# Tail phase of a two-layer transformer kernel: a new order of the 30 slots, and VectorE alone splits the last layer's activations

## Chip, cores and metric

One core of one Trainium2 chip. The metric is the device time of one launch in microseconds (us); the time before is the median of three runs.

## What is computed

An input x of 16 sequences, 512 rows and 256 columns passes four residual steps. Each has the form `x = x + g * f(layernorm(x) * (1 + c) + s)`, where g, c and s are small vectors per sequence, made from a conditioning input. The four functions f are: softmax attention with 16 heads; a feed-forward pair of matrices with gelu, whose weights are first composed from low-rank pieces; causal linear attention; and at last one affine layer:

```
q = elu(h @ Wq) + 1 ; k = elu(h @ Wk) + 1 ; v = h @ Wv      # third step, 16 heads of 16
S_t = S_{t-1} + k_t v_t^T ; z_t = z_{t-1} + k_t
y_t = (q_t S_t) / (q_t . z_t + 1e-6) ; f = y @ W_proj
lilora = up_aux @ (lora_up @ (lora_down @ down_aux))          # fourth step
f = h @ W^T + b + h @ lilora^T
```

## The kernel before

One program has four phases, one behind the other with a barrier between: a setup with the softmax attention (`softmax_phase`), the feed-forward step (`ffn_phase`), and `tail_phase`, which does the third and the fourth step together. Only `tail_phase` and the class `Norm` that it uses are touched.

**Tiles.** One sequence ("element" b, of n = 16) is 4 row tiles of 128 partitions by 256 columns (`T` = 4). Activations that feed a large matmul stand transposed, as 2 tiles (`C` = 2, "part" 0 and 1) of 128 by 512. Products keep near fp32 accuracy by splitting each operand into a high and a low part (hi rounded to fp32r, lo = x - hi) and making three passes (`PASSES`).

**PSUM.** Eight banks: four hold scores (`st`), one the values (`pv`), and three (`gen`, 0 to 2) are shared by all other products. Before TensorE writes a shared bank, `bank_free` (L860) waits for the semaphore that `read` (L855) names: the last reader of that bank's last content.

**Order.** The table `PLAN` (L832) is written out by hand for one body. Each entry is (slot, what, part, offset of the element, shared bank). TensorE issues the entries in the order of the list. Every other engine walks through slots 0 to 29 (`SLOTS`) and at each asks `due` (L873) which steps of `ACT_STEPS`, `DVE_STEPS` or `POOL_STEPS` fall there: a step stands a fixed number of slots behind its TensorE entry. So a slot is no time: it only fixes the order in which each engine issues, and semaphores hold the rest together. `elements` runs body b for b = -1 to 17, with bodies 4 to 13 in a hardware loop. Body b works on element b's scores and values, on the normalisation, q, k, v of b + 1 (offset 1), on the projection of b - 1, and on the last layer of b - 2.

**Entries.** "scores" (part 0 to 3, a group of 4 heads): 32 small matmuls (L1181), then VectorE masks two banks with `tri` (L1092) and ScalarE copies the other two (L982), which GpSimd masks (L956, step "mask"). "values": 32 matmuls (L1207) that wait for both, then six (L1216, `before`) that add the states of earlier chunks and wait for `sums` (L1103). "nrm": transposes of the values (L1224), which ScalarE copied out of `pv` (L987), then VectorE divides (L1144, L1146, L1152). "aT": transposes of that (L1276); ScalarE writes the high part (L1030), VectorE the low (L1157). "o": projection (L1285), then VectorE multiplies with the gate (L1165) and GpSimd adds the residual (`add`, L938), which makes `x2`. "hT": transposes of the normalised next element (L229), ScalarE's affine (`modulate`, L236), VectorE's split into hi (L255) and lo (L257). "qk": part 0 and 2 are q, 1 and 3 are k (L1237), then `ex` on ScalarE (L999), `low` and the feature on VectorE (L1126, L1135, step "feat"); for k also two copies `km` on ScalarE (L1008). "v" (L1251, L1024), "kn" (L1244, L1014) and "kv" (L1192, with `sums` on VectorE) make the states. "hT2" and "out" are the last layer: "hT2" transposes the second normalisation's result, ScalarE applies the affine twice from the same bank, once in fp32 (L236) and once rounded (`modulate_hi`, L242), and VectorE subtracts (`lo`, L249); "out" is a bias matmul (L1265) and twelve others (L1270), then VectorE multiplies with the gate (L1119) and GpSimd adds `x2` (`add2`, L943). SyncE stores the result.

**Normalisations.** Each element has two. VectorE takes the statistics (L193, one for each row tile, in slots `STATISTICS` and `STATISTICS2`) and the variance (L202 to L205), GpSimd the inverse root (`rsqrt`, L209, L211), ScalarE normalises four row tiles (L223).

**Queues.** SyncE issues in each body: load of element b + 2, load of the residual and gate of b - 1, store of b - 2, each behind its semaphore.

Of the kernel before, what the change touches and what calls it, by code (L numbers as in the profile page):

```python
# [24 lines left out]
P = 128  # L25
# [131 lines left out]
class Norm:  # L157


    def __init__(self, m, x_in, consts, scale, shift, copies, name="ln", x=None):  # L160
        self.x_in, self.k, self.scale, self.shift = x_in, consts, scale, shift
        self.stream = x_in if isinstance(x_in, Stream) else None
        self.loads = self.stream is None and x is None
        self.x = self.stream.x if self.stream else m.sb(f"{name}_x", [P, T, D]) if self.loads else x
        self.stats = m.sb(f"{name}_stats", [P, T, 6])
        self.mv = m.sb(f"{name}_mv", [P, T, 2])
        self.veps = m.sb(f"{name}_veps", [P, T])
        self.rstd = m.sb(f"{name}_rstd", [P, T])
        self.nmr = m.sb(f"{name}_nmr", [P, T])
        self.minus_mean = m.sb(f"{name}_minus_mean", [P, T])  # L170
        self.n = m.sb(f"{name}_n", [P, T, D])
        self.h32 = m.sb(f"{name}_h32", [P, C, S])
        self.h = [[m.sb(f"{name}_h{i}_{part}", [P, C, S], F32R) for part in ("hi", "lo")] for i in range(copies)]
        self.s = {}
        for signal in ("x_loaded", "bn_done", "aggregating", "mv_done", "veps_done", "rstd_done", "nmr_done", "normed",
                     "hT_ready", "h32_done", "h_hi_done", "h_lo_done"):
            self.s[signal] = m.sem(f"{name}_{signal}")
# [6 lines left out]
    def rows(self, b, t):  # L184
        return self.x[:, ds(b, 1), t, :].rearrange("p o d -> p (o d)") if self.stream else self.x[:, t, :]

# [582 lines left out]
def tail_phase(nc, m, n, x_in, x_out, weights, norm, gates, consts, w_t, bias, low_rank, gates2, mods2):  # L769
# [43 lines left out]
    pick = m.sb("pick", [P, P], F32R)  # L813
    x2 = m.sb("x2", [P, T, D])
    gated2 = m.sb("gated2", [P, T, D])
    gate2 = m.sb("gate2", [P, n, D])
    norm2 = Norm(m, None, consts, *mods2, copies=1, name="ln2", x=x2)
    h2 = norm2.h[0]
# [12 lines left out]
    SLOTS = 30  # L831
    PLAN = [(0, "scores", 0, 0, None), (1, "nrm", 3, -1, 0), (1, "qk", 2, 0, 1), (2, "kv", 0, 0, 2), (3, "hT2", 0, -2, 0),  # L832
            (4, "values", 0, 0, None), (5, "hT2", 1, -2, 1), (5, "qk", 3, 0, 2), (6, "aT", 0, -1, 0), (6, "aT", 1, -1, 1),
            (7, "scores", 1, 0, None), (8, "nrm", 0, 0, 2), (9, "o", 0, -1, 0), (10, "hT", 0, 1, 1), (11, "hT", 1, 1, 2),
            (11, "out", 0, -2, 0), (12, "out", 1, -2, 1), (13, "values", 1, 0, None), (14, "o", 1, -1, 2),
            (15, "scores", 2, 0, None), (16, "kn", 1, 0, 0), (16, "nrm", 1, 0, 1), (17, "qk", 0, 1, 2), (18, "kv", 1, 0, 0),
            (20, "values", 2, 0, None), (23, "scores", 3, 0, None), (24, "nrm", 2, 0, 1), (24, "qk", 1, 1, 2),
            (25, "v", 0, 1, 0), (27, "values", 3, 0, None), (28, "v", 1, 1, 1), (29, "kn", 0, 1, 2)]
    STATISTICS = (0, 4, 5, 6)
    STATISTICS2 = (18, 18, 20, 20)  # L840

    ACT_STEPS = {"scores": (("copy", 1),), "values": (("oT", 2),), "hT": (("hT", 1),), "hT2": (("hT2", 1),), "v": (("v", 2),),
                 "aT": (("aT", 1),), "kn": (("kn", 1),), "qk": (("ex", 1), ("km", 4))}
    DVE_STEPS = {"scores": (("copy", 1),), "kv": (("sums", 1),), "hT": (("hT", 2),), "hT2": (("lo2", 3),), "nrm": (("nrm", 1),),
                 "aT": (("aT", 2),), "o": (("o", 2),), "out": (("out", 2),), "qk": (("feat", 2),)}
    POOL_STEPS = {"scores": (("mask", 2),)}

    def read(what, part, bb):

        sem, per = {"nrm": (s["on_done"], 4), "hT": (norm.s["h32_done"], C), "qk": (s["feat_done"], 4), "v": (s["v_done"], 2),  # L850
                    "aT": (s["aT_lo_done"], C), "o": (s["gated_done"], 2), "kn": (s["kn_done"], C),
                    "kv": (s["sums_done"], C), "hT2": (norm2.s["h_hi_done"], C), "out": (s["gated2_done"], 2)}[what]
        return sem, per * bb + part + 1
# [25 lines left out]
    with nc.Block() as block:  # L879
# [31 lines left out]
        def _(e):  # L911
# [21 lines left out]
            def add(b, i):  # L933

                rows = slice(2 * i, 2 * i + 2)
                e.wait_ge(s["gated_done"], 2 * b + i + 1)
                since(e, s["y_done"], 2 * (b - 1) + i + 1)
                e.tensor_tensor(x2[:, rows, :], xres[:, rows, :], gated[:, rows, :], ALU.add).then_inc(s["x_done"], 1)  # L938

            def add2(b, i):  # L940
                rows = slice(2 * i, 2 * i + 2)
                e.wait_ge(s["gated2_done"], 2 * b + i + 1)
                e.tensor_tensor(gated2[:, rows, :], gated2[:, rows, :], x2[:, rows, :], ALU.add).then_inc(s["y_done"], 1)  # L943

            def body(b):
                for slot_ in range(SLOTS):
                    if slot_ == 11 and valid(b + 2, n):
                        norm.rsqrt(e, b + 2)
                    if slot_ == 22 and valid(b - 1, n):
                        norm2.rsqrt(e, b - 1)  # L950
                    for step, g, bb, _ in due(POOL_STEPS, b, slot_):
                        for i in range(2):
# [4 lines left out]
                                            base=0, channel_multiplier=-1).then_inc(s["masked"], 1)  # L957
                    if slot_ in (14, 16) and valid(b - 2, n):
                        add2(b - 2, (slot_ - 14) // 2)
                    if slot_ in (15, 18) and valid(b - 1, n):  # L960
                        i = (slot_ - 15) // 3
                        if i == 0:
# [72 lines left out]
        def _(e):  # L1035
# [787 lines left out]
```

## Time and profile before

| | us |
|---|---|
| median of 3 runs | 2124.82 (2123.64 to 2127.17) |
| the profiled execution, its own time | 2128.23 |
| its span, first to last instruction | 2126.5 |
| tail phase, about | 1448 to 2126.5 |
| mean granted TensorE clock | 0.965 |

The span leaves 1.7 us around it. All rows are of the profiled execution, in us from the start of its span. In an idle entry such as `[1.40 <-DVE lin_sums L1103]` the engine stood idle for so long ahead of the instruction, until the named one was done.

### The profile page before, as it was taken

What the parts mean: (1) busy time and instruction counts of PE and PEld (TensorE: products, weight loads), DVE (VectorE), ACT (ScalarE), POOL (GpSimd) and SP (SyncE); (2) the same over time, 40 slices, a digit from 0 to 9 for tenths busy, and PEclk for the clock granted to TensorE, in tenths of its full rate; (3) what the DMA queues carried; (4) which work ended last, traced back from release to release, by engine and by line L of the source; (5) the groups of instructions that cost most, each with busy time, mean ns of one, the idle gap of its engine ahead of it and who ended that gap; (6) DMA issues with size and microseconds to landing.
All of it is one profiled execution on the core that took longest, in us unless ns stands there. A gap on an engine that the chain in (4) does not pass through costs nothing. (4 is left out here: it accounts for less than half of the span.)

```text
span 2126.5 us, 50311 instructions
## 1 busy us (share of the span) xinstructions
PE 1886.9 (89%) x16538; PEld 1526.7 (72%) x16538; DVE 1404.7 (66%) x4197; ACT 1066.2 (50%) x2001; POOL 539.0 (25%) x802
## 2 busy tenths in 40 slices
PE   5799999999999999949799999996988988988985
PEld 4567667676766676637789999994777777777774
DVE  4678778787877787725456666664666666666662
ACT  1366566566656665524433333333565565655642
POOL 2322222222322232210001111212223323233232
PEclk9899999999999999979999999997999999999996
DMA  2444444444444444249721111101211101001000
GB/s 101 86 86 97 92 93 96 89 96 93 96 89 94 93 96 84 54 102 200 179 78 40 58 41 39 39 31 38 86 34 56 42 32 64 32 32 64 23 34 33
DMA packets 76532, 154.87 MB, mean 73 GB/s; under 512 B 18829, under 2 KB 30566, under 8 KB 76134
## 3 DMA queue, kind: packets, MB, share of 16 engines
q1 hardware_dynamic: 74342, 152.63, 29.8%
q8 instruction: 67, 1.10, 0.2%
q10 hardware_dynamic: 2048, 0.53, 0.1%
q14 instruction: 75, 0.61, 0.1%
HBM read 77.00 MB, written 25.23 MB: 48 GB/s over the span
## 5 line engine op out<-in xcount | busy, mean ns | idle before, releaser
L582 DVE CUSTOM_DVE_ANT_0 soft_nat<-soft_nat,soft_neg_mask 128x512 f32<-128x512 f32 (+3 forms) x1024 | 478.9, 516 | 145.5 <-PE soft_nat L655 131.4
L509 ACT ACTIVATE soft_pT<-soft_st 128x512 f32<-128x512 f32 x640 | 375.2, 598 | 322.5 <-PE soft_st L670 320.6
L487 POOL TENSOR_SCALAR_AFFINE_SELECT soft_pT<-soft_pT 128x256 f32<-128x256 f32 (+1 forms) x384 | 177.2, 483 | 614.1 <-ACT soft_pT L509 574.6
L670 PE MATMUL soft_st<-soft_pack 97*128 97x512 f32 (+3 forms) x1024 | 291.8, 347 | 27.5 <-DMA soft_pack<-soft_mrow 25.3
L655 PE MATMUL soft_nat<-soft_pack 96*128 96x512 f32 (+3 forms) x1024 | 283.2, 338 | 14.2 <-DVE soft_mcol L582 7.6
L655 PEld LDWEIGHTS soft_nat<-soft_pack 96*128 96x128 f32 x1024 | 176.6, 194 | 60.3 <-issue 27.3
L670 PEld LDWEIGHTS soft_st<-soft_pack 97*128 97x128 f32 x1024 | 167.0, 192 | 51.5 <-DMA soft_pack<-soft_mrow 44.8
L1684 ACT ACTIVATE ffn_g<-ffn_up 128x512 f32<-128x512 f32 x128 | 76.7, 599 | 221.8 <-PE ffn_up L1731 220.9
L684 PE MATMUL soft_pv<-soft_pT,soft_vaug 128*32 128x512 f32 (+3 forms) x2048 | 167.8, 446 | 1.5 <-ACT soft_oT L524 1.5
L956 POOL TENSOR_SCALAR_AFFINE_SELECT lin_pT<-lin_pT 128x512 f32<-128x512 f32 x128 | 78.6, 635 | 304.8 <-ACT lin_pT L982 304.8
L1744 PE MATMUL ffn_down<-ffn_w_hi,ffn_g_lo 128*128 128x256 f32 x512 | 144.9, 283 | 0.0
L1744 PE MATMUL ffn_down<-ffn_w_lo,ffn_g_hi 128*128 128x256 f32 x512 | 144.8, 283 | 0.0
L582 DVE DVE_READ_ACCUMULATOR2_ANT soft_mcol<- 128x1 f32 x1024 | 144.4, 141 | 0.0
L1744 PE MATMUL ffn_down<-ffn_w_hi,ffn_g_hi 128*128 128x256 f32 x512 | 144.3, 282 | 0.0
L1092 DVE TENSOR_TENSOR lin_pT<-lin_st,lin_tri 128x512 f32<-128x512 f32 x128 | 82.3, 685 | 75.1 <-PE lin_st L1181 75.1
L684 PEld LDWEIGHTS soft_pv<-soft_pT,soft_vaug 128*32 128x32 f32 x2048 | 54.4, 110 | 103.8 <-issue 99.9
L1708 DVE CAST ffn_g_hi<-ffn_g 128x512 fp32r<-128x512 f32 x128 | 58.3, 456 | 103.8 <-ACT ffn_g L1684 103.8
L209 POOL TENSOR_TENSOR ffn_ln_rstd<-ffn_ln_veps,top_minus_half 128x4 f32<-128x4 f32 x16 | 18.5, 1155 | 377.1 <-DVE ffn_ln_veps L205 377.1
L1710 DVE TENSOR_TENSOR ffn_g_lo<-ffn_g,ffn_g_hi 128x512 fp32r<-128x512 f32 x128 | 103.3, 807 | 4.4
L1744 PEld LDWEIGHTS ffn_down<-ffn_w_hi,ffn_g_hi 128*128 128x128 f32 x512 | 97.6, 191 | 5.3
L1744 PEld LDWEIGHTS ffn_down<-ffn_w_lo,ffn_g_hi 128*128 128x128 f32 x512 | 97.6, 191 | 5.0
L1744 PEld LDWEIGHTS ffn_down<-ffn_w_hi,ffn_g_lo 128*128 128x128 f32 x512 | 97.6, 191 | 0.0
(230 smaller groups left out, 4311.3 us busy)
## 6 DMA issues: line engine op xcount, KB each, us to landing
soft_pack<-soft_split SPq DMA_DIRECT2D x768, 64.0 KB, 2.4
soft_ln_x<-in_x SPq DMA_DIRECT2D x16, 512.0 KB, 3.6
soft_xres<-in_x SPq DMA_DIRECT2D x16, 512.0 KB, 3.9
x_after<-soft_xres SPq DMA_DIRECT2D x16, 512.0 KB, 2.7
comp_raw<-in_b SPq DMA_DIRECT2D x32, 256.0 KB, 5.2
comp_raw<-in_a SPq DMA_DIRECT2D x32, 256.0 KB, 5.0
ffn_x<-x_after SPq DMA_DIRECT2D x16, 512.0 KB, 4.0
x_after<-ffn_x SPq DMA_DIRECT2D x16, 512.0 KB, 2.9
```

The source lines that it names most:

```text
L487: e.affine_select(out=part, in_=part, pattern=[[0, part.shape[1]], [1, P]], compare_op=ALU.is_ge, fill=0.0, base=0, channel_multiplier=-1) ...
L509: e.activation(dst, bank[:], ACT.Exp, scale=float(HD) ** -0.5).then_inc(s[f"exp{i}_done"], 1)
L582: mm = e.tensor_tensor_reduce(bank[:, at:at + keys], bank[:, at:at + keys], neg_mask[:, S - keys:S], 1.0, LOWEST, ALU.add, ALU.max, cols[: ...
L655: mm = e.matmul(bank[:, at:at + keys], pack[0:MAX_ROW, 0, hd, P * t:P * t + P], pack[0:MAX_ROW, 1, hd, 0:keys], start=(i == 0), stop=True, ...
L670: mm = e.matmul(bank[:, at:at + S - P * t], pack[0:rows, 1, hd, P * t:P * t + P], pack[0:rows, 0, hd, P * t:S], start=True, stop=True, ski ...
L684: mm = e.matmul(pv[32 * hd:32 * hd + 32, P * j:S], vaug[par][:, j, 4 * G + hd, :], pT[G % 2][:, sl, at:at + S - P * j], start=(j == 0), st ...
L956: e.affine_select(out=rows, in_=rows, pattern=[[0, T], [1, P]], compare_op=ALU.is_ge, fill=0.0, base=0, channel_multiplier=-1).then_inc(s[ ...
L1092: e.tensor_tensor(pT[part % 2][:, i, :].rearrange("p (t x) -> p t x", t=T), st[i][:].rearrange("p (t x) -> p t x", t=T), tri[:].rearrange( ...
L1684: e.activation(g32[:, j % 2, :], up[j % 2][:], ACT.Gelu_apprx_tanh).then_inc(s["gelu_done"], 1)
L1708: e.tensor_copy(g[0][:, j % RING, :], g32[:, j % 2, :]).then_inc(s["g_hi_done"], 1)
L1710: e.tensor_tensor(g[1][:, j % RING, :], g32[:, j % 2, :], g[0][:, j % RING, :].bitcast(F32), ALU.subtract).then_inc(s["g_lo_done"], 1)
L1744: mm = e.matmul(bank[:, t % 2 * D:(t % 2 + 1) * D], g[z][:, j % RING, t * P:(t + 1) * P], w2[a][:, j, :], start=(i == 0 and j == 0 and t % ...
```

## The change

It touches seven places. (1) A new `PLAN`, with new slots for the statistics, the variances, the inverse roots and the normalisations; the second normalisation's four ScalarE instructions move from slots 23 to 26 of the body before into slots 2 to 5 (so offset -2 in place of -1). "values" stays between its scores; "hT2" now uses bank 2 for both parts, "o" bank 0 for both. (2) In "hT2", ScalarE reads the bank once (`modulate`), and `modulate_hi` is no longer called. (3) VectorE runs `split` (L255, L257) in place of `lo` (L249), two slots behind the entry in place of three. (4) A wait on `out_ready`, which guards the old h2, moves from ScalarE to VectorE. (5) The bank of "hT2" is free once the fp32 copy is made, no longer once the rounded one is. (6) `x2` has two buffers, the second for the last element alone, whose `add` no longer waits for the `add2` of the element before. (7) GpSimd's `add2` and `add` move from slots 14, 16 and 15, 18 to 20, 22 and 21, 23.

```diff
-    PLAN = [(0, "scores", 0, 0, None), (1, "nrm", 3, -1, 0), (1, "qk", 2, 0, 1), (2, "kv", 0, 0, 2), (3, "hT2", 0, -2, 0),
-            (4, "values", 0, 0, None), (5, "hT2", 1, -2, 1), (5, "qk", 3, 0, 2), (6, "aT", 0, -1, 0), (6, "aT", 1, -1, 1),
-            (7, "scores", 1, 0, None), (8, "nrm", 0, 0, 2), (9, "o", 0, -1, 0), (10, "hT", 0, 1, 1), (11, "hT", 1, 1, 2),
-            (11, "out", 0, -2, 0), (12, "out", 1, -2, 1), (13, "values", 1, 0, None), (14, "o", 1, -1, 2),
-            (15, "scores", 2, 0, None), (16, "kn", 1, 0, 0), (16, "nrm", 1, 0, 1), (17, "qk", 0, 1, 2), (18, "kv", 1, 0, 0),
-            (20, "values", 2, 0, None), (23, "scores", 3, 0, None), (24, "nrm", 2, 0, 1), (24, "qk", 1, 1, 2),
-            (25, "v", 0, 1, 0), (27, "values", 3, 0, None), (28, "v", 1, 1, 1), (29, "kn", 0, 1, 2)]
-    STATISTICS = (0, 4, 5, 6)
-    STATISTICS2 = (18, 18, 20, 20)
+    PLAN = [(0, "scores", 0, 0, None), (1, "nrm", 3, -1, 0), (2, "qk", 2, 0, 1), (2, "kv", 0, 0, 2), (3, "aT", 0, -1, 0),
+            (4, "values", 0, 0, None), (6, "aT", 1, -1, 1), (6, "hT2", 0, -2, 2), (7, "qk", 3, 0, 0), (8, "scores", 1, 0, None),
+            (9, "nrm", 0, 0, 1), (9, "hT2", 1, -2, 2), (10, "o", 0, -1, 0), (11, "values", 1, 0, None), (13, "hT", 0, 1, 1),
+            (13, "hT", 1, 1, 2), (14, "o", 1, -1, 0), (15, "scores", 2, 0, None), (16, "kn", 1, 0, 1), (17, "nrm", 1, 0, 2),
+            (17, "out", 0, -2, 0), (18, "kv", 1, 0, 1), (19, "out", 1, -2, 2), (20, "values", 2, 0, None), (22, "qk", 0, 1, 0),
+            (23, "scores", 3, 0, None), (24, "nrm", 2, 0, 1), (25, "qk", 1, 1, 2), (28, "v", 0, 1, 0),
+            (27, "values", 3, 0, None), (28, "v", 1, 1, 1), (29, "kn", 0, 1, 2)]
+    STATISTICS = (10, 11, 12, 13)
+    STATISTICS2 = (22, 22, 25, 25)
...
-    DVE_STEPS: "hT2": (("lo2", 3),)
+    DVE_STEPS: "hT2": (("split2", 2),)
...
-    "hT2": (norm2.s["h_hi_done"], C)
+    "hT2": (norm2.s["h32_done"], C)
...
     # GpSimd
-                since(e, s["y_done"], 2 * (b - 1) + i + 1)
+                if not isinstance(b, int) or b < n - 1:
+                    since(e, s["y_done"], 2 * (b - 1) + i + 1)
...
-                    if slot_ == 11 and valid(b + 2, n):
+                    if slot_ == 15 and valid(b + 2, n):
                         norm.rsqrt(e, b + 2)
-                    if slot_ == 22 and valid(b - 1, n):
+                    if slot_ == 27 and valid(b - 1, n):
                         norm2.rsqrt(e, b - 1)
...
     # ScalarE
-                    if slot_ in (13, 14, 15, 16) and valid(b + 2, n):
-                        norm.normalise(e, b + 2, slot_ - 13)
-                    if slot_ in (23, 24, 25, 26) and valid(b - 1, n):
-                        norm2.normalise(e, b - 1, slot_ - 23)
+                    if slot_ in (18, 19, 20, 21) and valid(b + 2, n):
+                        norm.normalise(e, b + 2, slot_ - 18)
+                    if slot_ in (2, 3, 4, 5) and valid(b - 2, n):
+                        norm2.normalise(e, b - 2, slot_ - 2)
...
                         if step == "hT2":
-                            since(e, s["out_ready"], 2 * bb)
                             norm2.modulate(e, bb, part, bank)
-                            norm2.modulate_hi(e, bb, part, bank, 0)
...
     # VectorE
-                        if slot_ == 10:
+                        if slot_ == 14:
                             norm.variance(e, b + 2)
-                        if slot_ == 21:
+                        if slot_ == 26:
                             norm2.variance(e, b - 1)
...
-                        if step == "lo2":
-                            norm2.lo(e, bb, part, 0)
+                        if step == "split2":
+                            since(e, s["out_ready"], 2 * bb)
+                            norm2.split(e, bb, part, 0)
```

## Rows read from the trace of the kernel before

**Rows 1.** Windows: length, busy time (instructions) of PE, PEld, DVE, ACT, POOL; PEclk; DMA share, GB/s

```profile
1547.00:2051.00 504.00, 450.40 (x6128) 383.56 (x6120) 328.42 (x795) 287.22 (x517) 165.46 (x206) 1.00 0.12 42
1695.00:1734.00 39.00, 34.78 (x475) 29.62 (x474) 25.47 (x62) 22.33 (x40) 12.91 (x16) 1.00 0.13 44
2080.00:2126.50 46.50, 24.21 (x118) 20.85 (x110) 11.09 (x25) 9.32 (x15) 8.82 (x8) 0.65 0.06 23
```

**Rows 2.** Waits between 1480 and 2075 us: total us, times, longest

```profile
PE lin_pv L1216 <- DVE lin_sums L1103: 30.1, 32, 1.4
...
PE lin_gen L1285 <- DVE lin_aT_lo L1157: 17.9, 15, 1.2
...
PE lin_gen L1265 <- DVE lin_gated L1165: 7.1, 13, 0.9
```

**Rows 3.** Timeline, the first and the last of fourteen first "out" entries at full pace

```profile
1557.39 0.50 PE L1265 MATMUL lin_gen<-lin_bias_rows,lin_pick 128*128 128x512 f32 x1 [0.50 <-DVE lin_gated L1165]
...
2061.39 0.50 PE L1265 MATMUL lin_gen<-lin_bias_rows,lin_pick 128*128 128x512 f32 x1 [0.87 <-DVE lin_gated L1165]
```

**Rows 4.** Timeline of one body, PE's five gaps and two of their releasers

```profile
1702.75 0.94 PE L1216 MATMUL lin_pv<-lin_qT,lin_sums 128*128 128x128 f32 x6 [0.50 <-DVE lin_sums L1103]
...
1709.63 0.48 PE L1285 MATMUL lin_gen<-lin_w_hi,lin_aT_hi 128*128 128x256 f32 x2 [1.23 <-DVE lin_aT_lo L1157]
...
1712.75 0.50 PE L1265 MATMUL lin_gen<-lin_bias_rows,lin_pick 128*128 128x512 f32 x1 [0.53 <-DVE lin_gated L1165]
...
1725.14 0.94 DVE L1103 TENSOR_TENSOR lin_sums<-lin_gen,lin_own 128x768 f32<-128x768 f32 x1
...
1726.14 0.94 PE L1216 MATMUL lin_pv<-lin_qT,lin_sums 128*128 128x128 f32 x6 [1.40 <-DVE lin_sums L1103]
...
1730.69 1.23 POOL L956 TENSOR_SCALAR_AFFINE_SELECT lin_pT<-lin_pT 128x512 f32<-128x512 f32 x2 [1.78 <-ACT lin_pT L982]
...
1732.02 1.08 PE L1207 MATMUL lin_pv<-lin_pT,lin_vaug 128*32 128x128 f32 x32 [0.45 <-issue]
```

**Rows 5.** Groups by line from 1500 us on: count, busy us, mean ns, idle before

```profile
L1092 DVE TENSOR_TENSOR lin_pT<-lin_st,lin_tri 128x512 f32<-128x512 f32 x122 | 78.4, 685 | 71.5 <-PE lin_st L1181 71.5
...
L1152 DVE TENSOR_TENSOR lin_on<-lin_gen,lin_rec 128x256 f32<-128x256 f32 x62 | 26.3, 424 | 2.1
...
L242 ACT ACTIVATE lin_ln_h_hi<-lin_gen,top_mods 128x512 fp32r<-128x512 f32 x32 | 24.7, 772 | 0.0
...
L193 DVE BATCH_NORM_STATS2 lin_ln_stats<-lin_x 128x6 f32<-128x256 f32 x64 | 23.7, 413 | 0.8 <-POOL lin_x L938 0.8
...
L249 DVE TENSOR_TENSOR lin_ln_h_lo<-lin_ln_h,lin_ln_h_hi 128x512 fp32r<-128x512 f32 x32 | 21.8, 680 | 11.0 <-ACT lin_ln_h_hi L242 11.0
...
L257 DVE TENSOR_TENSOR lin_ln_h_lo<-lin_ln_h,lin_ln_h_hi 128x512 fp32r<-128x512 f32 x28 | 20.4, 727 | 1.0
...
L255 DVE CAST lin_ln_h_hi<-lin_ln_h 128x512 fp32r<-128x512 f32 x28 | 11.9, 424 | 1.2 <-ACT lin_ln_h L236 0.6 <-issue 0.4
```

**Rows 6.** Timeline, one small GpSimd operation beside a VectorE one, and alone

```profile
1713.20 0.69 DVE L257 TENSOR_TENSOR lin_ln_h_lo<-lin_ln_h,lin_ln_h_hi 128x512 fp32r<-128x512 f32 x1
1713.28 0.67 POOL L211 TENSOR_TENSOR lin_ln_nmr<-lin_ln_minus_mean,lin_ln_rstd 128x4 f32<-128x4 f32 x1
...
1728.72 0.20 POOL L211 TENSOR_TENSOR lin_ln_nmr<-lin_ln_minus_mean,lin_ln_rstd 128x4 f32<-128x4 f32 x1
```

**Rows 7.** Timeline of the last full body (b = 15) and the drain behind it

```profile
2046.27 1.17 PE L1181 MATMUL lin_st<-lin_qT,lin_km 32*128 32x128 f32 x32
...
2074.09 1.17 PE L1181 MATMUL lin_st<-lin_qT,lin_km 32*128 32x128 f32 x32
...
2079.09 1.13 PE L1207 MATMUL lin_pv<-lin_pT,lin_vaug 128*32 128x128 f32 x32 [3.24 <-issue]
...
2087.38 1.12 PE L1276 MATMUL lin_gen<-top_ident,lin_on 128*128 128x128 f32 x4 [0.73 <-ACT lin_ln_h_hi L242]
...
2104.61 0.75 DVE L193 BATCH_NORM_STATS2 lin_ln_stats<-lin_x 128x6 f32<-128x256 f32 x2 [0.77 <-POOL lin_x L938]
```

More of the change, by code:

```diff
@@ L157, with __init__ @@
 class Norm:
-    def __init__(self, m, x_in, consts, scale, shift, copies, name="ln", x=None):
+    def __init__(self, m, x_in, consts, scale, shift, copies, name="ln", rows_of=None):
         self.x_in, self.k, self.scale, self.shift = x_in, consts, scale, shift
         self.stream = x_in if isinstance(x_in, Stream) else None
-        self.loads = self.stream is None and x is None
-        self.x = self.stream.x if self.stream else m.sb(f"{name}_x", [P, T, D]) if self.loads else x
+        self.loads, self.rows_of = self.stream is None and rows_of is None, rows_of
+        self.x = self.stream.x if self.stream else m.sb(f"{name}_x", [P, T, D]) if self.loads else None
         self.stats = m.sb(f"{name}_stats", [P, T, 6])
@@ L184, in rows @@
     def rows(self, b, t):
-        return self.x[:, ds(b, 1), t, :].rearrange("p o d -> p (o d)") if self.stream else self.x[:, t, :]
+        if self.stream:
+            return self.x[:, ds(b, 1), t, :].rearrange("p o d -> p (o d)")
+        return self.x[:, t, :] if self.loads else self.rows_of(b)[:, t, :]
     def statistics(self, e, b, t):
@@ L813, in tail_phase, with sum_of @@
     pick = m.sb("pick", [P, P], F32R)
-    x2 = m.sb("x2", [P, T, D])
+    x2 = m.sb("x2", [P, 2, T, D])
     gated2 = m.sb("gated2", [P, T, D])
     gate2 = m.sb("gate2", [P, n, D])
-    norm2 = Norm(m, None, consts, *mods2, copies=1, name="ln2", x=x2)
+    def sum_of(b):
+        return x2[:, 1 if isinstance(b, int) and b == n - 1 else 0]
+    norm2 = Norm(m, None, consts, *mods2, copies=1, name="ln2", rows_of=sum_of)
     h2 = norm2.h[0]
@@ L831, in tail_phase @@
     SLOTS = 30
-    PLAN = [(0, "scores", 0, 0, None), (1, "nrm", 3, -1, 0), (1, "qk", 2, 0, 1), (2, "kv", 0, 0, 2), (3, "hT2", 0, -2, 0),
-            (4, "values", 0, 0, None), (5, "hT2", 1, -2, 1), (5, "qk", 3, 0, 2), (6, "aT", 0, -1, 0), (6, "aT", 1, -1, 1),
-            (7, "scores", 1, 0, None), (8, "nrm", 0, 0, 2), (9, "o", 0, -1, 0), (10, "hT", 0, 1, 1), (11, "hT", 1, 1, 2),
-            (11, "out", 0, -2, 0), (12, "out", 1, -2, 1), (13, "values", 1, 0, None), (14, "o", 1, -1, 2),
-            (15, "scores", 2, 0, None), (16, "kn", 1, 0, 0), (16, "nrm", 1, 0, 1), (17, "qk", 0, 1, 2), (18, "kv", 1, 0, 0),
-            (20, "values", 2, 0, None), (23, "scores", 3, 0, None), (24, "nrm", 2, 0, 1), (24, "qk", 1, 1, 2),
-            (25, "v", 0, 1, 0), (27, "values", 3, 0, None), (28, "v", 1, 1, 1), (29, "kn", 0, 1, 2)]
-    STATISTICS = (0, 4, 5, 6)
-    STATISTICS2 = (18, 18, 20, 20)
-    ACT_STEPS = {"scores": (("copy", 1),), "values": (("oT", 2),), "hT": (("hT", 1),), "hT2": (("hT2", 1),), "v": (("v", 2),),
-                 "aT": (("aT", 1),), "kn": (("kn", 1),), "qk": (("ex", 1), ("km", 4))}
-    DVE_STEPS = {"scores": (("copy", 1),), "kv": (("sums", 1),), "hT": (("hT", 2),), "hT2": (("lo2", 3),), "nrm": (("nrm", 1),),
+    PLAN = [(0, "scores", 0, 0, None), (1, "nrm", 3, -1, 0), (2, "qk", 2, 0, 1), (2, "kv", 0, 0, 2), (3, "aT", 0, -1, 0),
[3 rows of a table added]
+            (17, "out", 0, -2, 0), (18, "kv", 1, 0, 1), (19, "out", 1, -2, 2), (20, "values", 2, 0, None), (22, "qk", 0, 1, 0),
[3 more added lines that the diff above has]
+    STATISTICS2 = (22, 22, 25, 25)
+    ACT_STEPS = {"scores": (("copy", 1),), "values": (("oT", 2),), "hT": (("hT", 1),), "hT2": (("hT2", 1),),
+                 "v": (("v", 2),), "aT": (("aT", 1),), "kn": (("kn", 1),), "qk": (("ex", 1), ("km", 4))}
+    DVE_STEPS = {"scores": (("copy", 1),), "kv": (("sums", 1),), "hT": (("hT", 2),), "hT2": (("split2", 2),), "nrm": (("nrm", 1),),
                  "aT": (("aT", 2),), "o": (("o", 2),), "out": (("out", 2),), "qk": (("feat", 2),)}
@@ L851, in read @@
                     "aT": (s["aT_lo_done"], C), "o": (s["gated_done"], 2), "kn": (s["kn_done"], C),
-                    "kv": (s["sums_done"], C), "hT2": (norm2.s["h_hi_done"], C), "out": (s["gated2_done"], 2)}[what]
+                    "kv": (s["sums_done"], C), "hT2": (norm2.s["h32_done"], C), "out": (s["gated2_done"], 2)}[what]
         return sem, per * bb + part + 1
@@ L936, in add @@
                 e.wait_ge(s["gated_done"], 2 * b + i + 1)
-                since(e, s["y_done"], 2 * (b - 1) + i + 1)
-                e.tensor_tensor(x2[:, rows, :], xres[:, rows, :], gated[:, rows, :], ALU.add).then_inc(s["x_done"], 1)
+                if not isinstance(b, int) or b < n - 1:
+                    since(e, s["y_done"], 2 * (b - 1) + i + 1)
+                e.tensor_tensor(sum_of(b)[:, rows, :], xres[:, rows, :], gated[:, rows, :], ALU.add).then_inc(s["x_done"], 1)
             def add2(b, i):
@@ L942, in add2 @@
                 e.wait_ge(s["gated2_done"], 2 * b + i + 1)
-                e.tensor_tensor(gated2[:, rows, :], gated2[:, rows, :], x2[:, rows, :], ALU.add).then_inc(s["y_done"], 1)
+                e.tensor_tensor(gated2[:, rows, :], gated2[:, rows, :], sum_of(b)[:, rows, :], ALU.add).then_inc(s["y_done"], 1)
             def body(b):
                 for slot_ in range(SLOTS):
-                    if slot_ == 11 and valid(b + 2, n):
+                    if slot_ == 15 and valid(b + 2, n):
                         norm.rsqrt(e, b + 2)
-                    if slot_ == 22 and valid(b - 1, n):
+                    if slot_ == 27 and valid(b - 1, n):
                         norm2.rsqrt(e, b - 1)
@@ L957, in body @@
                                             base=0, channel_multiplier=-1).then_inc(s["masked"], 1)
[L958 to L961, printed above, removed]
+                    if slot_ in (20, 22) and valid(b - 2, n):
+                        add2(b - 2, (slot_ - 20) // 2)
+                    if slot_ in (21, 23) and valid(b - 1, n):
+                        i = (slot_ - 21) // 2
                         if i == 0:
```

## Prediction

> **What bounds the kernel now.** I first read the windows by stage, to see the tail phase alone: from 1547 to 2051 us TensorE is busy 450 of 504 us at the full clock (1.00, which is 2.4 GHz), VectorE 328, ScalarE 287, GpSimd 165; a single body shows the same shares [rows 1]. So TensorE, fed in list order, sets the pace, and what can be won is the time in which it stands still. The list of waits says for what: VectorE's `sums` 30.1 us, the low part of aT 17.9, the gate product ahead of "out" 7.1 [rows 2]. Third, the distance between equal entries: the first "out" starts at 1557.39 and, thirteen bodies on, at 2061.39 [rows 3]; 504.0 / 13 = 38.77 us for one body. Last, the timeline of one body: five gaps, 0.50, 1.23, 0.53, 1.40 and 0.45 [rows 4], together 4.11, each in the same place in all bodies. The reader should see that all have one cause: a short VectorE (once GpSimd) operation that stands too late in its engine's queue, not a shortage of that engine. Second `sums`: it is issued at 1725.14, just after a feature, and TensorE goes on at 1726.14. The gap before "values" 3 carries the label issue, but GpSimd's mask began at 1730.69 and took 1.23 for two, so it ended at 1731.92, 0.10 before TensorE went on [rows 4]. It is late because ScalarE made the second normalisation ahead of the copy.
>
> **ScalarE.** It loses L242, 32 times 0.772 = 24.7 us [rows 5], 1.54 us in each body. It is busy 22.3 of 39 [rows 1], and no gap in rows 4 hangs on it except through the mask, so this alone is priced at nothing in the full bodies; if its cover were gone it could give at most 1.54 a body.
>
> **VectorE.** `lo` at 0.680 becomes cast plus `lo` at 0.424 + 0.727 [rows 5]: 0.47 more per part, 0.94 a body, 15 us over the run. It goes from 25.5 to 26.4 of 39 [rows 1]: hidden, unless the queue around it is full, which is priced next. The cast reads SBUF at 0.424, where ScalarE's second read of PSUM took 0.772. The wait on `out_ready` now stands on VectorE, but that "out" was a body ago: nothing.
>
> **The new order, gap by gap.** I walked one body with the durations of the trace. First gap: `sums` (slot 3) now comes before the feature of qk 2 (slot 4), and aT 0 stands between kv and values: gone. Second gap: the low parts of aT are made in slots 5 and 8, and hT2, qk, scores and nrm stand between the last aT and o: gone. Third gap: "out" 0 has scores, kn and nrm between it and o 1, but is on o's bank; see below. Fourth gap: second `sums` (slot 19) comes before the features of q (24), and "out" 1, 1.77 us long, stands between kv and values: gone. Fifth: the second normalisation has left the place ahead of the copy of scores 3: gone. TensorE's work without gaps is 38.77 - 4.11 = 34.66; an entry that nothing waits behind shows its pipeline's end as well, which I estimate at 0.1 to 0.15 for each of five gaps, so 34.0.
>
> **What is late next.** VectorE's queue from qk 3's feature to o 1's gate product: feature, two masked copies, four statistics, a division, split of hT2, o 0's gate product, variance, two splits of hT, o 1's gate product. At 0.69 to 0.73 for each of eight wide ones, 0.42 for each of three casts, 0.47 for `low`, 0.413 for each statistics, 0.424 and some 0.4 for the division and an estimated 0.95 for the variance [rows 5] this is 10.8 us, less some 1.2 as neighbours overlap: 9.6. It starts about 0.8 behind qk 3's end, so it is through at 10.4 plus a semaphore; TensorE's entries between (scores, nrm, hT2, o, values, hT, o, scores, kn, nrm) take about 9.5. So o 0, o 1 and "out" 0, all on bank 0, wait about 1.0 us together. A second chain is close: qk 0, exp, feature, copy, statistics, division, variance, feature of k, two `km`, the evictions of v, then qk 2 on the bank of v 1; by my walk it has 0.26 us to spare, so I allow 0.2, and 0.15 for the loop's own branches. A body then takes 34.0 + 1.35 = 35.35, and saves 3.4. The unknown here is this residue: at best 0 (34.0, saving 4.8), at worst what the trace shows now on the same kind of waits, 4.1, which would save nothing; nearest is the walk, so 1.35, and the range goes by 0.3 and 2.8. Thirteen bodies: 13 x 3.4 = **44 us**.
>
> **The last full body.** From its first scores to "values" 3 body 15 takes 2079.09 - 2046.27 = 32.8 [rows 7]. Scores 3 to values 3 takes 5.0, of which 3.24 idle, for the normalisation of element 14 stands before ScalarE's copy; without it there remain scores, two copies and a mask: 1.3 + 0.5 + 0.2 + 1.25 + 0.1 = 3.35. The stretch before has the usual gaps, some 3.7, and a shorter queue on VectorE: saves 3.8. Together **5.5 us**.
>
> **The first bodies.** Of the waits in rows 2, fourteen bodies with 1.90 and 1.23 take 26.6 and 17.2; 3.5 and 0.7 remain for bodies 0 and 1. Less a residue and with the mask's gap: **3 us** won.
>
> **The drain.** Behind values 3 the last element has a chain of its own at a mean clock of 0.65, part of it at 1.2 GHz [rows 1]. aT of element 15 now goes ahead of hT2 of 14 and starts about 2.7 sooner (2087.38 waited for ScalarE's second read [rows 7]). But hT2's two parts share a bank, o 1 shares o 0's and waits for its gate product, and both "out" of element 14 follow o 1, while GpSimd still does `add2` of 14 before each `add` of 15. By the walk the last two statistics start 27.6 us behind values 3, not 2104.61 - 2079.09 = 25.5: 2.1 lost. On one bank hT2's second part waits for ScalarE's first, 0.4 more. **2.5 us** lost. The second buffer of x2 frees a wait that the queue's order imposes anyway: nothing.
>
> **Queues.** SyncE's load waits for a normalisation that is five slots later, and its store for an `add2` six slots later; the load is needed some 20 us on, the next gate product on that buffer most of a body on. Priced at nothing; if that cover went, a 3 us landing would show.
>
> **The sum.** -44 - 5.5 - 3 + 2.5 = -50. The profiled execution's own 2128.2 becomes 2078; it stands 3.4 above the median 2124.8, from which I give 2074.8, so **2075**.
>
> **A rule against it.** At 1728.72 GpSimd's L211 takes 0.20; at 1713.28, beside a VectorE subtraction from 1713.20 to 1713.89, it takes 0.67, to 1713.95 [rows 6]: it stood until VectorE was through. The Trainium skill, "SBUF — State Buffer", on contention, says that VectorE and GpSimd take a shared port pair as a whole, and that a VectorE cast, or an operation on two SBUF operands while GpSimd reads, holds it for its full length; by that rule, with which this row agrees, each added cast may hold up a mask or an `add`.
>
> **Rivals.** (a) *The residue is near nothing* (chance 0.14): VectorE's neighbours overlap more than I took; 0.3 a body in place of 1.35 gives 14 us more, 2061. For it: VectorE stood idle 71.5 us before 122 of L1092, 4.7 for the eight of a body [rows 5]. Against: the queue named has no hole. (b) *VectorE's local queue binds* (0.16): the wait at o and out is 2.5 us more than I have, for the cast, the split and the second division fall in the fullest stretch; then the body takes some 37.2 and saves 1.6: 21 + 6 us, 2098. (c) *GpSimd is the bound* (0.09), the case on the slow side: `add2`, `add`, `add2`, `add` now stand together between "out" and the mask of scores 3, four at 1.28 and then two masks in 1.23, 6.4 us plus 0.8 for the gate product; "values" 3 comes 10.5 behind out 0, so 3.3 to spare. Held up once each by a VectorE operation as in rows 6, they lose at most 6 x 0.69 = 4.1, of which 0.8 a body would show. The full bodies turn slower only where these steps take 3.3 + 3.4 = 6.7 us longer, by further holds that no row shows, and the run, with 6 us won at its ends, at 7.2; at 8 longer a body is 1.3 worse than now, 13 x 1.3 - 6 = 11 us, 2136. (d) *The port rule in its mild form* (0.05): each added cast (two a body) delays one GpSimd step by 0.42, 0.8 a body inside the 3.3 to spare: 2075, no other time. (e) *Nothing moves* (0.04): the gaps are filled by waits elsewhere, 2125.
>
> **Chances.** The forecast has 0.52, (a) 0.14, (b) 0.16, (c) 0.09, (d) 0.05, (e) 0.04. Within 0.2% means 4 us, about what a measurement of this kernel can tell from no change. Faster: 0.52 + 0.14 + 0.16 + 0.05 = 0.87; same 0.04; slower 0.09. The range reaches from (a), 2060, to a little past (b), 2101, and leaves out the slow case, no change and the ends of (a) and (b).
>
> **What would show it.** Right: a body of 35.0 to 35.8 between first "out" entries; no gap before either L1216 nor before "values" 3; gaps of some 0.2 to 0.4 before L1285 or L1265, released by the gate product L1165; VectorE's cast beside hT2; values 3 of element 15 about 27.3 us behind its first scores; the last statistics 27 to 28 us after that. Wrong: gaps of 1 us before L1285, L1265 or L1237 (case b), GpSimd's mask of scores 3 late (case c), or a lower clock between 1547 and 2051.

## The result, and the profile after

The changed kernel takes 2058.1 us (median of four executions, 2056.99 to 2070.44) where the kernel before took 2125.99 (four, 2123.64 to 2135.15): ratio 0.9683, 95% interval 0.9642 to 0.9723. A second comparison with more executions gave 0.9708 (0.9684 to 0.9732), 2060.5 us against 2119.9. The forecast was 2075, a gain of 50 us; the gain is 59 to 68. The profiled execution of the changed kernel took 2070.44 us, with a span of 2067.1.

The windows of the kernel after, for two stretches of the tail phase (columns as in [rows 1]):

```profile
1547.00:2020.00 473.00, 466.11 (x6350) 396.63 (x6349) 345.38 (x846) 274.64 (x497) 179.26 (x215) 1.00 0.14 48
1689.00:1724.30 35.30, 34.88 (x475) 29.62 (x474) 25.98 (x66) 21.07 (x39) 13.44 (x16) 1.00 0.15 48
```

The second line answers to the single body in [rows 1]: the same 475 matmuls, busy for the same 34.8 to 34.9 us, now stand in 35.3 us where 38.9 were needed. VectorE has 26.0 instead of 25.5, ScalarE 21.1 instead of 22.3.

Timeline of one body after, the places that answer to the five gaps of [rows 4], and the two gaps that are left:

```profile
1689.69 0.50 PE L1292 MATMUL lin_gen<-lin_w_hi,lin_aT_hi 128*128 128x256 f32 x2 [0.22 <-DVE lin_gated L1172]
...
1693.61 0.50 PE L1272 MATMUL lin_gen<-lin_bias_rows,lin_pick 128*128 128x512 f32 x1 [0.20 <-DVE lin_gated L1172]
...
1699.12 0.94 PE L1223 MATMUL lin_pv<-lin_qT,lin_sums 128*128 128x128 f32 x6
...
1705.88 1.08 PE L1214 MATMUL lin_pv<-lin_pT,lin_vaug 128*32 128x128 f32 x32
```

The line numbers have moved by seven (L1265 is now L1272, L1285 is L1292, L1216 is L1223). L1223 and L1214 carry no gap any more. What remains is 0.22 before o 1 and 0.20 before "out" 0, both for VectorE's gate product on the shared bank. In VectorE's timeline of the same body it has no pause from the variance at 1690.12 on to the gate product of o 1:

```profile
1692.26 0.69 DVE L259 TENSOR_TENSOR lin_ln_h_lo<-lin_ln_h,lin_ln_h_hi 128x512 fp32r<-128x512 f32 x1
...
1692.87 0.68 DVE L1172 TENSOR_TENSOR lin_gated<-lin_gen,lin_gate 128x512 f32<-128x512 f32 x1
```

The gate product starts 0.61 after the start of the last subtraction of hT's split, as closely as wide VectorE operations follow each other here, while the "o" that it reads had ended at 1691.4. So it was held by the queue and not by its data.

The time is best split by the first scores matmul of each element, which the timeline gives, with the kernel before traced twice and the one after twice; the tail begins at its first transposes. The last column is the forecast; "to the first scores" (body -1) is the one stretch for which the prediction has no term:

| stretch of the tail phase, us | before | before again | after | after again | forecast of the change |
|---|---|---|---|---|---|
| to the first scores | 24.5 | 22.2 | 20.0 | 20.0 | 0 |
| bodies 0 and 1 | 64.5 | 63.3 | 60.6 | 60.7 | -3 |
| bodies 2 to 14 | 504.6 | 504.5 | 457.8 | 457.9 | -44 |
| body 15, to values 3 | 32.8 | 32.8 | 27.6 | 27.6 | -5.5 |
| drain | 47.4 | 49.2 | 48.6 | 48.6 | +2.5 |
| tail phase | 673.8 | 672.0 | 614.6 | 614.7 | -50 |

The change is worth 57.4 to 59.2 us by the traces. That the medians show up to 68 must then come mostly from elsewhere; no trace was made of those executions, but over the traces of kernels whose earlier phases are the same, the tail starts anywhere between 1443.7 and 1460.8 us, so a median of four or five executions can be off by several us.

### The profile page after: what moved, and what is told of

The parts are those of the page before. It is cut to its first block and busy times, and to the rows that moved or that the text cites. A ratio compares the mean times of both kernels' runs of the same rounds, so it can differ in the third digit from the quotient of the medians.

```text
span 2067.1 us, 50288 instructions
## 1 busy us (share of the span) xinstructions
PE 1880.5 (91%) x16538; PEld 1524.1 (74%) x16538; DVE 1412.5 (68%) x4229; ACT 1046.1 (51%) x1969; POOL 545.4 (26%) x802
## 3 DMA queue, kind: packets, MB, share of 16 engines
q8 instruction: 75, 1.23, 0.3%
```

## The experiments

**The changed kernel again** (no edit), for the second ratio and trace above.

> The changed kernel once more, for a ratio to the kernel before from the same chip and a second trace. Theory (queue order): 2057 to 2060 us where the kernel before gives 2125, a body of 35.3 us, first scores at 1472.6, values 3 of element 15 at 2018.6. Rival (half of the distance between -50 and -67 lies outside the tail phase): the phases before 1448 us are shorter than in the trace of the kernel before.

Measured: ratio 0.9708 (0.9684 to 0.9732); body 35.30 us, tail phase 614.7. First scores and values 3 came 5 us earlier than expected only because the tail started at 1447.5 instead of 1452.6. The two traces of the changed kernel begin their tail at 1452.6 and 1447.5, those of the kernel before at 1452.7 and 1448.9: the phases ahead scatter as widely with the change as without it. So the rest of the 68 must lie ahead of the tail, as the rival says, but these traces give no sign that it is an effect of the change.

**The kernel before again** (no edit).

> The kernel before, traced again. Theory (the tail phase is the same from one execution to the next, the phases ahead of it scatter): body 38.9, from the first transposes of the tail to the end of the span 672 to 676 us, while the start of the tail moves by several us. Rival (the tail phase scatters): more than 3 us from 673.8.

Measured: body 38.93 us, tail phase 672.0, started at 1448.9. As the theory has it, with three exceptions that go with the clock: the fill (24.5 and 22.2), body 0 (31.0 and 29.9) and the drain (47.4 and 49.2), see the last section.

**The new order with the old split.**

```diff
-    "hT2": (("split2", 2),)
+    "hT2": (("lo2", 2),)
...
                             norm2.modulate(e, bb, part, bank)
+                            norm2.modulate_hi(e, bb, part, bank, 0)
```

> The new order with the old split: ScalarE reads each bank of hT2 twice (1.54 us more a body), VectorE only subtracts (0.94 us less). Theory (the order wins it all, VectorE's queue ahead of o 1 and out 0 is what remains): body 34.8 to 35.1 instead of 35.3, the gaps before the second o and the first out shrink from 0.22 and 0.20 to 0, drain up to 1.3 us longer, together 2 to 6 us under the changed kernel. Rival (the split is needed, ScalarE would be late): body 35.8 or more, 2065 us or more.

The edit also puts the wait on `out_ready` back on ScalarE and the release of the bank back behind the rounded copy.

Measured: ratio to the kernel before 0.9719 (0.9695 to 0.9743), 2059.9 us, body 35.11. The order alone takes 3.83 of 38.94 us from the body; VectorE's split then adds 0.18. The rival is out. But the expected loss of both gaps is a miss: 0.21 stays before "out" 0 for the gate product, and the other changed its place and its releaser (TensorE's timeline):

```profile
1643.84 0.51 PE L1292 MATMUL lin_gen<-lin_w_hi,lin_aT_hi 128*128 128x256 f32 x2 [0.21 <-DVE lin_kT L1142]
```

This is o 0, no longer o 1: its bank holds k until VectorE has made the feature (L1142). Ahead of the feature in VectorE's queue stands the subtraction of hT2, and that waits for ScalarE's second read; the same chain is shown below for the kernel with both edits. The work that leaves one queue holds up another.

**The old order with the new split.**

```diff
-    "hT2": (("lo2", 3),)
+    "hT2": (("split2", 3),)
...
-                            norm2.modulate_hi(e, bb, part, bank, 0)
```

> The old order with the new split: all five gaps keep their releasers. Theory (order wins it): within 5 us of the kernel before, 2120 to 2130, body 38.4 to 39.2; the second gap (low part of aT) moves by -0.6 to +0.5, as ScalarE is earlier and VectorE later. Rival (ScalarE's second read was the brake): 2110 or less.

Here the wait on `out_ready` moves to VectorE and the bank is free behind the fp32 copy, as in the changed kernel.

Measured: ratio 1.0014 (0.9994 to 1.0034), 2122.4 us, body 39.24. The rival is out. TensorE's timeline shows the second gap, 1.23 before, now 1.69; the cast, which VectorE makes ahead of the low part of aT, starts 0.45 before the operation behind it:

```profile
1740.84 0.47 PE L1284 MATMUL lin_gen<-lin_w_hi,lin_aT_hi 128*128 128x256 f32 x2 [1.69 <-DVE lin_aT_lo L1156]
```

**The statistics in slot 0**, in the changed kernel.

```diff
-    STATISTICS = (10, 11, 12, 13)
+    STATISTICS = (0, 0, 0, 0)
...
-                        if slot_ == 14:
+                        if slot_ == 0:
                             norm.variance(e, b + 2)
```

> The changed kernel with the first normalisation's four statistics and its variance moved from slots 10 to 14 to slot 0, into 2.9 us in which VectorE stands idle: 2.2 us less in the queue between the feature of k and the gate product of o 1. Theory (that queue is all that remains, as the prediction had it): both gaps of 0.2 vanish and what hides behind them, body 34.4 to 34.9, 2045 to 2054 us. Rival (TensorE's own issue is the floor at 35.3 less 0.4 of visible gaps): body 34.85 to 34.95, 2050 to 2053. Rival (another wait takes over): body 35.3 or more.

Measured: ratio to the kernel before 0.9692 (0.9664 to 0.9720), body 34.58 us, 0.71 less. The median, 2056.4 us, lies above the 2045 to 2054 expected, and only 4.1 under the 2060.5 of the changed kernel; bodies 2 to 14 take 449.5 in place of 457.8, so the trace has 8.3. The window of exactly one body has no idle TensorE left:

```profile
1670.00:1704.58 34.58, 34.58 (x473) 29.59 (x472) 26.03 (x66) 21.06 (x40) 13.22 (x17) 1.00 0.16 49
```

So the queue was all that visibly remained, and I take 34.58 for TensorE's floor with this order. Taking the 0.42 of visible gaps off 35.29 would give 34.87; the other 0.29 went with the same edit, though no gap of the timeline shows them. The changed kernel has a witness of its own: body 14, the first for which no element b + 2 is left and VectorE so takes no such statistics (nor ScalarE its normalisation), runs in 34.44, and in 34.45 with the edit.

**Both: statistics in slot 0, and ScalarE's second read back.**

> New order, statistics in slot 0 as in stats_early, and ScalarE makes both copies again. Theory (with the queue relieved TensorE issues without a pause, so that the split's place no longer counts): body 34.5 to 34.65, as stats_early's 34.58. Rival (ScalarE's second read still holds a bank): body 34.8 or more.

Measured: 34.86 us a body (0.9715, 0.9687 to 0.9744), so here the theory fell and the rival's number came. The gap, and what stands ahead of it (timeline):

```profile
1780.04 0.69 DVE L251 TENSOR_TENSOR lin_ln_h_lo<-lin_ln_h,lin_ln_h_hi 128x512 fp32r<-128x512 f32 x1 [0.91 <-ACT lin_ln_h_hi L244]
...
1781.95 0.51 PE L1293 MATMUL lin_gen<-lin_w_hi,lin_aT_hi 128*128 128x256 f32 x2 [0.23 <-DVE lin_kT L1143]
```

ScalarE's second read (L244) runs from 1779.17 to 1779.94. VectorE, idle for 0.91, then makes the subtraction, and right behind it, at 1780.65, the feature of k that frees o 0's bank; ScalarE's exponential, which the feature also needs, was done at 1780.43. So the second read holds the bank, but the bank of k and not its own, through VectorE's queue.

The same move of the split costs 0.18 a body where VectorE's queue is full (35.29 against 35.11) and brings 0.28 where it is not (34.58 against 34.86).

**Sums first**, in the kernel before: in slots 3 and 19 VectorE does `sums` ahead of the feature.

```diff
-                    for step, part, bb, bank in due(DVE_STEPS, b, slot_):
+                    for step, part, bb, bank in sorted(due(DVE_STEPS, b, slot_), key=lambda x: x[0] != "sums"):
```

> The kernel before with one change: where a feature and sums fall in one slot (3 and 19), VectorE does sums first. Theory (each gap is a short step too late in its queue): the gaps of 0.50 and 1.40 before L1216 vanish, the gap before the first o stays within 0.5 of 1.23, body 36.9 to 37.3 instead of 38.9, 2090 to 2098 us where the kernel before gives 2120. Rival (the feature that now comes later holds its own reader as long): body 38.3 or more.

Measured: ratio 0.9956 (0.9931 to 0.9980), body 38.36. A miss: 1.7 us were freed at the two places (0.50, and 1.40 less the 0.21 below) and 0.58 arrived. The rival's number came, but not by its chain: the gaps before "o" and "out" stayed at 1.23 and 0.53. The timeline has the rest, before "values" 3, where the gap was 0.45:

```profile
1724.14 0.94 PE L1216 MATMUL lin_pv<-lin_qT,lin_sums 128*128 128x128 f32 x6 [0.21 <-DVE lin_sums L1103]
...
1728.07 1.09 ACT L223 ACTIVATE lin_ln_n<-lin_x,lin_ln_nmr,lin_ln_rstd 128x256 f32<-128x256 f32 x2 [2.37 <-POOL lin_ln_nmr L211]
...
1729.81 1.23 POOL L956 TENSOR_SCALAR_AFFINE_SELECT lin_pT<-lin_pT 128x512 f32<-128x512 f32 x2 [1.78 <-ACT lin_pT L982]
...
1731.14 1.08 PE L1207 MATMUL lin_pv<-lin_pT,lin_vaug 128*32 128x128 f32 x32 [1.56 <-issue]
```

TensorE came sooner to a mask that had not become sooner by as much: 0.45 was only what showed of that chain behind the other gap.

**The second normalisation late**, in the kernel before.

```diff
-                    if slot_ in (23, 24, 25, 26) and valid(b - 1, n):
-                        norm2.normalise(e, b - 1, slot_ - 23)
+                    if slot_ in (2, 3) and valid(b - 2, n):
+                        for t in range(2):
+                            norm2.normalise(e, b - 2, 2 * (slot_ - 2) + t)
```

> The kernel before with one change: the second normalisation's four ScalarE instructions go from slots 23 to 26 into slots 2 and 3 of the next body. Theory (the parts of the new order only work together): the gap of 0.45 before values 3 vanishes and values 3 of element 15 comes 1.5 to 1.8 us sooner, but hT2 0 stands fifth in TensorE's list and now waits 0.8 to 1.8 us for its input in each body; body 39.2 to 40.2 instead of 38.9, the run no faster than the kernel before. Rival (each part gives its own gap back): body 38.4 to 38.6.

Measured: ratio 1.0002 (0.9984 to 1.0020), body 39.08, between the two but with the theory's mechanism in the trace: no gap before "values" 3, and before hT2 0

```profile
1694.88 0.63 PE L229 MATMUL lin_gen<-top_ident,lin_ln_n 128*128 128x128 f32 x4 [1.19 <-ACT lin_ln_n L223]
```

Values 3 of element 15 came 0.9 us sooner after its first scores, not 1.5 to 1.8. In this list, with hT2 so near its head, the move does not pay; in the new one hT2 stands further down, and in the full bodies no gap is left before it.

**One bank in the fill**, in the kernel before: in body -1 alone qk 0 uses bank 0.

```diff
+    def bank_at(j, body):
+        at, what, part, off, bank = PLAN[j]
+        if isinstance(body, int) and body == -1 and (what, part) == ("qk", 0):
+            return 0
+        return bank
```

> The kernel before with one change: in body -1 alone qk 0 goes to bank 0 instead of 2, so qk 1 no longer waits until VectorE has read qk 0. Theory (the 4.5 us won ahead of the first scores are this one bank): from the phase's first transposes to the first scores 20 to 21.5 us where the kernel before has 24.5; the body stays 38.9. Rival (the fill is shorter for VectorE's earlier steps): 24 or more.

Measured: 21.4 us to the first scores, 24.5 and 22.2 without, 20.0 in the changed kernel. The number lies in the range of the theory, and the theory still fell: 2.3 of the 4.5 are the difference between two executions of the kernel before, and one bank does not bring all of the other 2.2. TensorE's timeline of the kernel before (its second trace):

```profile
1463.14 0.74 PE L1237 MATMUL lin_gen<-lin_ln_h_hi,lin_w_hi 128*128 128x512 f32 x2 [2.31 <-DVE lin_qT L1135]
```

and of the experiment, TensorE and VectorE, where that wait is gone and a new one of 0.82, for the small copy of the low-rank product, has come:

```profile
1458.84 1.05 PE L1244 MATMUL lin_gen<-lin_ln_h_hi,lin_w_hi 128*128 128x512 f32 x2
...
1462.11 0.68 DVE L1057 TENSOR_TENSOR lin_bias_rows<-lin_b,lin_b_hi 1x512 fp32r<-1x512 f32 x1
...
1464.35 0.63 PE L1305 MATMUL lin_st<-lin_t,lin_lut 4*50 4x256 f32 x2 [0.82 <-DVE lin_t L1061]
```

In the changed kernel's second trace that wait is not there either, and VectorE's line on the bias stands elsewhere:

```profile
1457.31 0.68 DVE L1055 TENSOR_TENSOR lin_bias_rows<-lin_b,lin_b_hi 1x512 fp32r<-1x512 f32 x1
```

VectorE prepares the bias in slot 20 of body -1, 1.4 us in three small operations. In the old table the first feature comes ahead of that slot (19), so that they stand between the two features and push back the copy; in the new one it comes behind (24), so that they fall into a time in which VectorE stands idle, and the copy (slot 27) goes ahead of the second feature. Of the 1.35 us between 21.36 and 20.01 this is about 0.9, and about 0.45 goes with the clock, which stayed at its low level until 13.9 us behind the first transposes in this run and until 12.5 in the two traces compared. So the bank is worth about 1.3 of the 2.2 us and the slot about 0.9; the slot's part is read from the traces and was not tested by itself.

**One buffer of x2**, in the changed kernel, with the wait on `y_done` for every element.

> The changed kernel with one buffer of x2, and the wait on y_done for every element. Theory (the queue's order imposes that wait anyway): drain 48.3 to 48.9 us, total of the tail phase 614.3 to 615.1. Rival (the second buffer shortens the drain): drain 49.5 or more.

Measured: drain 44.9 us, tail phase 611.0, neither theory's number. Everything up to values 3 is the same to 0.1 us. The windows of the two drains, first of this kernel and then of the changed kernel's second trace, show why:

```profile
2013.57:2058.50 44.93, 19.46 (x142) 16.60 (x142) 14.08 (x37) 8.93 (x15) 10.01 (x10) 0.76 0.10 36
```

```profile
2013.65:2062.20 48.55, 24.10 (x142) 20.86 (x142) 14.16 (x37) 8.94 (x15) 9.93 (x10) 0.67 0.09 33
```

Equal counts, equal time on the other engines, but a granted clock of 0.76 and 0.67, and 4.6 us of TensorE's busy time between them. So the clock is enough to account for the 3.6 us; that the second buffer is worth nothing is compatible with this but not shown to better than a us or two.

**An order of its own for the drain**, in the changed kernel.

```diff
+    DRAIN = [(1, "nrm", 3, -1, 0), (3, "aT", 0, -1, 1), (4, "aT", 1, -1, 2), (6, "hT2", 0, -2, 0), (8, "o", 0, -1, 1),
+             (9, "o", 1, -1, 2), (10, "hT2", 1, -2, 0), (14, "out", 0, -2, 1), (15, "out", 1, -2, 2)]
+    LAST = [(6, "hT2", 0, -2, 0), (7, "hT2", 1, -2, 1), (17, "out", 0, -2, 2), (19, "out", 1, -2, 0)]
...
    # in body n: GpSimd's adds in slots 11 and 13, its inverse root in 14; VectorE's statistics and variance in 13
```

> The changed kernel with an order and banks of their own for the two bodies behind the last scores: o of element 15 ahead of its neighbours, its two parts and those of hT2 on different banks, GpSimd adds element 15 before it finishes element 14, which the second x2 buffer allows. Theory (the drain is a chain of waits, held by shared banks and by the order): drain 38 to 42 us instead of 48.6, body 35.3, 6 to 10 us under the changed kernel. Rival (the half clock and the work itself set it): 46 or more.

`due` and `bank_free` take these tables for bodies 16 and 17.

Measured: drain 35.5 us, ratio to the kernel before 0.9676 (0.9646 to 0.9707), 2052.5 us. More than expected, in part by the clock, which was 0.84 in this drain. The last statistics begin 13.7 us behind values 3, where the changed kernel has 25.3.

**Best: the last one with the statistics in slot 0.**

> The changed kernel with the statistics in slot 0 and the drain's own order and banks. The two gains are in different stretches and add: body 34.6, drain 35 to 39 us, tail phase 592 to 597 us instead of 614.6, 18 to 23 us under the changed kernel. Rival (they overlap): less than 14.

Measured: ratio 0.9631 (0.9609 to 0.9652), 2041.4 us: it beats both kernels. Body 34.59, drain 37.3, tail phase 595.3, 19.3 us under the changed kernel, inside the 18 to 23 expected: 8.3 in bodies 2 to 14 and 11.3 in the drain, less 0.2 in the fill. This drain ran at 0.75, close to the 0.76 of the one-buffer kernel with its 44.9, so about 7.6 us of the drain are the order's and the banks', at like mean clock and by one trace of each.

## Why the prediction was off, point by point

**The five gaps**: as forecast, all five are gone. That each went by the step named for it is shown for the two before L1216 (sums first) and the one before values 3 (normalisation late); for the low part of aT and for "out" it is read from the new order. 1.35 us of residue was taken on a floor of 34.0. That the sum, 35.35, met the 35.29 of the loop bodies is luck, for two errors cancel: the floor is 34.58 (statistics in slot 0), and the residue is 0.71. The floor took the gaps of a 38.94 us loop body, 4.11, off a mean of 38.77 that includes shorter ones; 38.94 - 4.11 = 34.83, and only 0.25 of pipeline ends was there to win, where the 0.1 to 0.15 for each of five, which no row showed, took off 0.66. The residue's place was named rightly: o and "out" on bank 0, behind VectorE's queue. The second chain (qk 2 on the bank of v 1) never shows a gap in the traces after. The mechanism held, and the term was 2.7 us small: 3.4 for each of thirteen bodies is 44 us, and 46.7 were measured, since the thirteen take 38.81 on average before and 35.21 after, with 34.44 for body 14.

**The fill**: this is the step that failed. "The first bodies" priced bodies 0 and 1, and body -1 was put at nothing without a reason. The old table had both qk entries on bank 2, the new one has them on banks 0 and 2, so that the second no longer waits 2.3 us for VectorE, and VectorE's work on the bias fell out of the way of the features. At a like clock (22.2 and 20.0) this is 2.2 us, about 1.3 for the bank and 0.9 for the bias; in the first trace of each kernel it is 4.5, the rest of it with the clock. Of each bank in the new table I had asked whom it delays, of those in the old only in a full body.

**The last full body**: 5.5 forecast, 5.2 measured. **Bodies 0 and 1**: 3 forecast, 2.6 to 3.9, where the 3.9 has a stretch at the low clock in body 0 of the kernel before. **The drain**: 2.5 lost by forecast; 1.1 lost or 0.7 won by the traces, and the spread of the clock alone is 3.6. The waits were there as forecast: o 1 for the gate product of o 0, 0.78, and both `add` behind `add2` (the first of them below):

```profile
2031.04 0.80 PE L1292 MATMUL lin_gen<-lin_w_hi,lin_aT_hi 128*128 128x256 f32 x2 [0.78 <-DVE lin_gated L1172]
```

```profile
2038.92 1.29 POOL L951 TENSOR_TENSOR lin_gated<-lin_gated,lin_x 128x512 f32<-128x512 f32 x1 [17.73 <-DVE lin_gated L1126]
2040.16 1.26 POOL L946 TENSOR_TENSOR lin_x<-lin_xres,lin_gated 128x512 f32<-128x512 f32 x1
```

The last statistics began at 2043.90, 25.3 behind values 3 instead of 27.6: of the signs named for a right forecast, this is the one that did not come. The kernel before has 25.5 at the same place, so the 2.1 us that the walk lost up to there are not in the traces. How much of that is the clock, which fell 0.9 us behind values 3 in the kernel before and 6.7 us behind it here, stays open.

**ScalarE and VectorE**: ScalarE's lost instruction was priced at nothing, VectorE's cast at nothing outside the queue. In the old order the exchange costs 0.3 a body, in the new one 0.18, and it brings 0.28 once the queue is relieved. Neither is the source of the gain.

**The rivals**: (a), a residue near nothing, gave 2061, and the measured medians are nearest to it, but for another reason: the residue is 0.7, not 0.3, its body would be 34.3 and not 35.29, and the rest is the fill and the drain. (b) had the right queue and too much of it; its own sum does not come out either, for 2.5 more than 35.35 is 37.85 and not 37.2, which would have made it some 2107, beyond the range. (c) GpSimd never shows: before "values" 3 there is no gap. (d) no mask was held by an added cast: GpSimd's masks and additions take 1.23 and 1.28 as before. Only its inverse root grew, from 1.02 to 1.41 and 1.15, and TensorE shows no gap for it.

**The median**: -59.2 by the traces on 2124.8 would be 2065.6, inside the range from 2060. The first comparison's 2058.1 lies outside, the second one's 2060.5 just inside. The terms were 7 to 9 us small in sum: the fill 2.2 to 4.5, the thirteen bodies 2.7, the drain 1.4 to 3.2. The last 7 us I put down to the scatter of the phases ahead of the tail, which is argued from their spread and not shown for these executions. The range held the ends of the mechanism but nothing for executions that differ by 10 us and more ahead of it, while the only sign of that ahead of the run was the 3.4 us between the profiled execution and the median.

## What to carry to other kernels

Where one engine issues a fixed list and stands still a few times in each round, look for a short instruction that stands too late in another engine's queue, and walk a whole round before moving it: moved alone it frees a gap that the next chain fills (1.7 us freed, 0.58 won), and the steps moved together brought 3.65 of the 4.1 us of gaps a body. Price the round that fills the pipeline and the one that drains it entry by entry as well, with the banks of the old table as much as of the new: after this change the drain's own order was worth about 7.6 us at like mean clock, nearly as much as the best further edit of the loop (8.3 us over thirteen bodies). The steps that only prepare something, like the bias here, belong in that walk too. Which engine should do a piece of work has no answer of its own: it follows from which queue is full at that point.

## What the runs showed of the hardware

The granted clock in the sparse stretches differs from one execution to the next with the same program up to there: the 1.2 GHz level at the start of the tail lasted until 12.5 us after the first transposes in one trace of the kernel before and until 19.7 in the other, and in the drain it began 6 us behind values 3 in one and 20 us in another of two kernels that differ in the second x2 buffer alone. With it went 2.3 us in the fill of the first pair and 3.6 in the drain of the second. In body 0 one trace of the kernel before had the low level from 1489.5 to 1492.9, the other not, and that body took 31.0 and 29.9 us. In the full bodies, from 1547 us on, the clock stayed at 1.00 throughout, with gaps and without.

A VectorE cast that takes 0.41 to 0.43 everywhere else in that trace took 1.00 in the kernel with its own drain, where it began beside two additions of GpSimd on SBUF operands (timeline, all engines):

```profile
2027.32 2.63 POOL L958 TENSOR_TENSOR lin_x<-lin_xres,lin_gated 128x512 f32<-128x512 f32 x2 [7.50 <-DVE lin_gated L1185]
...
2029.23 1.00 DVE L257 CAST lin_ln_h_hi<-lin_ln_h 128x512 fp32r<-128x512 f32 x1 [0.62 <-ACT lin_ln_h L238]
```

GpSimd was through at 2029.95. It is the counterpart of [rows 6], where the small GpSimd operation waited. The same cast took 1.00 again in the kernel that adds the statistics in slot 0. The Trainium skill, "SBUF — State Buffer", section "Who interferes with whom", says that whichever of the two engines starts first holds the shared port pair and the other stands; by that rule, with which both rows agree, the cast had 0.72 to wait and 0.28 left, somewhat less than its 0.42, so part of its length may overlap with the wait.
